# A graph-and-attention kernel on eight cores: bf16 low products, finer key copies, a shared last mixture, and idle transposes in the feed-forward stage

## The edit

In self-attention the fp16 pair `Vh` goes; the low products read the first 65 columns of `Vb`, that is the two leading bf16 parts and the column of ones. The copies into `KS` are made in four pieces along the nodes instead of two. In the last mixture GpSimd multiplies expert 1 and adds `SX`, while VectorE does the others; the addition of `SX` at the start of the feed-forward stage is gone. The feed-forward weights are loaded by SyncE during the main block of self-attention. TensorE gets 56 transposes of the identity behind the last turn, and groups of 10 to 32 between the steps of the feed-forward stage; their results are not read. The two turns of the feed-forward stage use transposes instead of products with the identity. ScalarE does one Sqrt of one column at the start of the stage.

```diff
-        Vh = k.sb(outer, "sa_Vh", [P, NT, H, ONE + 1], F16)
...
-            HALVES = 2
+            PIECES = 4
...
-                    for w in range(HALVES):
-                        sp.wait_ge(low_done, E + (w + 1) * NC // HALVES)
-                        cols = slice(w * N // HALVES, (w + 1) * N // HALVES)
+                    for w in range(PIECES):
+                        sp.wait_ge(low_done, E + (w + 1) * NC // PIECES)
+                        cols = slice(w * N // PIECES, (w + 1) * N // PIECES)
                         for h in range(H):
                             for i, part in enumerate((khi, klo, khi)):
                                 sp.dma_start(KS[i * DH:(i + 1) * DH, h, cols], part[h * DH:(h + 1) * DH, cols]).then_inc(moved_in, 16)
...
-                            nc.scalar.activation(Vh[:, tiles, :, 0:DH], heads(pv[:, c % VS]), ACT.Copy).then_inc(vhis, 1)
...
-                        dve.tensor_tensor(Vh[:, tiles, :, DH:ONE], heads(pv[:, c % VS]), Vh[:, tiles, :, 0:DH],
-                                          ALU.subtract).then_inc(rests, 1)
...
+                @block.sync
+                def _(sp):
+                    fw.load(sp, a)
...
+                    pool.wait_ge(weighed, 1)
+                    pool.tensor_tensor(by_head(tmp[:, 1]), ATT[:, 1::E, :, 0:DH], weight(1), ALU.mult).then_inc(mixed, 1)
+                    pool.wait_ge(mixed, 1)
+                    plain = tmp[:, 1].rearrange("p t h d -> p t (h d)")
+                    pool.tensor_tensor(plain, plain, SX[:], ALU.add).then_inc(mixed, 1)
...
-                            mm = nc.tensor.matmul(po[0:ONE + 1, o:OWN], Vh[:, 2 * j + i, g // E], Pl[:, u % PSL, i, o:OWN], start=False,
+                            mm = nc.tensor.matmul(po[0:ONE + 1, o:OWN], Vb[:, 2 * j + i, g // E, 0:ONE + 1], Pl[:, u % PSL, i, o:OWN], start=False,
                                                   stop=(j == PJ - 1 and i == 1), skip_group_check=True)
...
+                    for i in range(56):
+                        nc.tensor.transpose(pm[:, 0, 0:P], k.ident[:], k.ident[:])
...
+                    dve.sem_inc(weighed, 1)
+                    ch.link(dve.tensor_tensor(by_head(tmp[:, 0]), ATT[:, 0::E, :, 0:DH], weight(0), ALU.mult))
+                    for e in (2, 3):
+                        ch.link(dve.tensor_tensor(by_head(mixed_in), ATT[:, e::E, :, 0:DH], weight(e), ALU.mult))
+                        ch.link(dve.tensor_tensor(tmp[:, 0], tmp[:, 0], mixed_in, ALU.add))
+                    dve.wait_ge(mixed, 2)
+                    ch.link(dve.tensor_tensor(mixed_in, tmp[:, 0], tmp[:, 1], ALU.add))
...
-                        ch.link(dve.tensor_tensor(by_head(tmp[:, min(e, 1)]), ATT[:, e::E, :, 0:DH], weight, ALU.mult))
-                        if e > 0:
-                            ch.link(dve.tensor_tensor(mixed_in if e == E - 1 else tmp[:, 0], tmp[:, 0], tmp[:, 1], ALU.add))
...
+    def load(self, sp, a):
+
+        for i, name in enumerate(("ln_g", "ln_b", "fnorm_g", "fnorm_b")):
+            sp.dma_start(self.ln[:, i], a[name].rearrange("(o n) -> o n", o=1).broadcast_to([P, F_DH])).then_inc(self.loaded, 16)
+        sp.dma_start(self.b2[:], a["fc2_b"].rearrange("(o n) -> o n", o=1).broadcast_to([P, F_DH])).then_inc(self.loaded, 16)
+        sp.dma_start(self.W1[:], a["fc1B"]).then_inc(self.loaded, 16)
+        sp.dma_start(self.W2[:], a["fc2B"]).then_inc(self.loaded, 16)
+        sp.dma_start(self.b1[:], a["fc1b"]).then_inc(self.loaded, 16)
+        sp.dma_start(self.fg[:], a["fgate_wT"]).then_inc(self.loaded, 16)
...
-            @block.sync
-            def _(sp):
-                for i, name in enumerate(("ln_g", "ln_b", "fnorm_g", "fnorm_b")):
-                    sp.dma_start(ln[:, i], a[name].rearrange("(o n) -> o n", o=1).broadcast_to([P, F_DH])).then_inc(loaded, 16)
-                sp.dma_start(b2[:], a["fc2_b"].rearrange("(o n) -> o n", o=1).broadcast_to([P, F_DH])).then_inc(loaded, 16)
-                sp.dma_start(W1[:], a["fc1B"]).then_inc(loaded, 16)
-                sp.dma_start(W2[:], a["fc2B"]).then_inc(loaded, 16)
-                sp.dma_start(b1[:], a["fc1b"]).then_inc(loaded, 16)
-                sp.dma_start(fg[:], a["fgate_wT"]).then_inc(loaded, 16)
...
-                pe.wait_ge(loaded, 16 * 9)
+                def engage(n):
+
+                    for i in range(n):
+                        nc.tensor.transpose(ph[:, 1, 0:P], k.ident[:], k.ident[:])
...
-                        mm = nc.tensor.matmul(pt[:, u % 2, t * P:(t + 1) * P], FN[:, c * CT + t], k.ident[:], start=(t == 0),
-                                              stop=True, skip_group_check=True)
+                        mm = nc.tensor.transpose(pt[:, u % 2, t * P:(t + 1) * P], FN[:, c * CT + t], k.ident[:])
                     mm.then_inc(turned, 1)
 
+                engage(32)
+                pe.wait_ge(std_in, 1)
+                engage(32)
+                pe.wait_ge(scaled, 1)
+                engage(10)
+                pe.wait_ge(loaded, 16 * 9)
...
                         nc.tensor.matmul(ph[:, i % 2], W1[:], FT[:, i * CW:(i + 1) * CW], start=True, stop=True).then_inc(hid, 1)
+                        engage(10)
...
+                engage(32)
+                pe.wait_ge(centred, QP + 1)
+                engage(12)
+                pe.wait_ge(std_in, 2)
+                engage(12)
+                pe.wait_ge(scaled, QP + 1)
+                engage(10)
...
+                nc.scalar.activation(std[:, 0:1], k.ones[:, 0:1], ACT.Sqrt)
...
-                ch.link(dve.tensor_tensor(MIX[:], MIX[:], SX[:], ALU.add))
```

More of the change, by code:

```diff
@@ L741, in build @@
         with ExitStack() as ctx:
+            fw = Forward(k, ctx)
             SX = k.sb(ctx, "sa_SX", [P, OT_N, D], F32)
             MIX = k.sb(ctx, "sa_MIX", [P, OT_N, D], F32)
-            stage_self_attention(k, a, SX, MIX)
-            stage_feed_forward(k, a, SX, MIX)
+            stage_self_attention(k, a, SX, MIX, fw)
+            stage_feed_forward(k, MIX, fw)
         stored = k.sem("stored")
@@ L1519, in _, with stage_self_attention @@
                             mm.then_inc(out_done, 1)
-def stage_self_attention(k, a, SX, MIX):
+def stage_self_attention(k, a, SX, MIX, fw):
     nc = k.nc
@@ L1611, in _ @@
                 def _(sp):
-                    sp.wait_ge(filled, 6)
+                    sp.wait_ge(filled, 5)
                     n = 0
@@ L1634, in _ @@
                 def _(pool):
-                    for n, (m, value) in enumerate(((ident16[:], 0.0), (Vb[:, :, :, ONE:ONE + 1], 1.0), (Vh[:, :, :, ONE:ONE + 1], 1.0),
-                                                    (ones_row[:], 1.0), (NP[ONE:ONE + 1], 1.0))):
+                    for n, (m, value) in enumerate(((ident16[:], 0.0), (Vb[:, :, :, ONE:ONE + 1], 1.0), (ones_row[:], 1.0), (NP[ONE:ONE + 1], 1.0))):
                         pool.memset(m, value).then_inc(filled, 1)
@@ L1640, in _ @@
                                        pattern=[[-1, P]], channel_multiplier=1).then_inc(filled, 1)
-                    pool.wait_ge(filled, 6)
+                    pool.wait_ge(filled, 5)
                     pool.wait_ge(low_done, E)
@@ L1670, in _ @@
                         if c >= VS:
-                            pe.wait_ge(rests, 2 * (c - VS + 1))
+                            pe.wait_ge(rests, c - VS + 1)
                         for t in range(CT):
@@ L1699, in _ @@
                             nc.scalar.activation(Vb[:, tiles, :, 0:DH], heads(pv[:, c % VS]), ACT.Copy).then_inc(vhis, 1)
-                            nc.scalar.activation(Vh[:, tiles, :, 0:DH], heads(pv[:, c % VS]), ACT.Copy).then_inc(vhis, 1)
                         if c >= 1:
                             tiles = slice((c - 1) * CT, c * CT)
-                            act.wait_ge(rests, 2 * c)
+                            act.wait_ge(rests, c)
                             nc.scalar.activation(Vb[:, tiles, :, DH:ONE], rest[:, (c - 1) % 2], ACT.Copy).then_inc(vmids, 1)
@@ L1725, in _ @@
                         tiles = slice(c * CT, (c + 1) * CT)
-                        dve.wait_ge(vhis, 2 * c + 2)
+                        dve.wait_ge(vhis, c + 1)
                         if c >= 2:
@@ L1757, in stage_self_attention @@
             rds, steps = k.sem("sa_rds"), k.sem("sa_steps")
-            e_in, e_out = k.sem("sa_exp_in"), k.sem("sa_exp_out")
+            e_in, e_out, weighed, mixed = k.sem("sa_exp_in"), k.sem("sa_exp_out"), k.sem("sa_weighed"), k.sem("sa_mixed")
             lows_pool, lows_dve = k.sem("sa_lows_pool"), k.sem("sa_lows_dve")
@@ L1800, in first_query, with weight @@
                 return 2 * j * QSTEP
+            by_head = lambda x: x.rearrange("p t h d -> p h t d")
+            def weight(e):
+                return lg[:, :, :, e].rearrange("p t h -> p h t").unsqueeze(3).broadcast_to([P, H, OT_N, DH])
             with nc.Block() as block:
+                @block.sync
+                def _(sp):
+                    fw.load(sp, a)
                 @block.gpsimd
```

(24 more changed lines are left out.)

## What the kernel has to compute

```python
x = x + L0_gnn(layernorm(x), adj)          # graph attention over 4096 nodes
x = x + L0_ffn(layernorm(x))               # shared MLP and 4 experts, top 2
x = x + L1_gnn(layernorm(x), adj)          # two-head masked attention
x = x + L1_ffn(layernorm(x))               # the part below, as (b, s, 128)
# L1_ffn
sx = einsum('bsh,ndh->bnsd', x, hl_w) + hl_b
q, k, v = per head n and expert e: sx @ wq, sx @ wk, sx @ wv
att = softmax(q k^T * d**0.5 + causal)
qkv = where(sx == 0, 0, att @ v)
out = concatenate the four experts
gs = softmax(out @ gate_w + gate_b)        # over the 4 experts
mixed = sum over e of out[e] * gs[e]
hn = layernorm(mixed + resid)              # groups of 32
hx = relu(where(fx == 0, 0, fx @ fc1_w.T + fc1_b)); hx = where(fx == 0, 0, hx @ fc2_w.T + fc2_b)
hx = layernorm(hx + fx)
fg = softmax(fout @ fgate_w.T)             # over the 4 heads
result = fout * fg
```

## Baseline

| | |
|---|---|
| time, median of 3 runs | 1750.47 us (1748.07 to 1750.85) |
| the profiled execution's own time | 1751.66 us |
| its span, slowest core (core 3) | 1749.8 us |
| busy share of the span | PE 91%, DVE 68%, ACT 55%, POOL 62% |
| granted TensorE clock, mean of core 3 | 0.956 |
| granted clock, 1690 to 1710 us | 0.81 |
| granted clock, 1710 to 1730 and 1730 to 1750 us | 0.50 and 0.50 |
| busy share of the DMA engines, 1347 to 1355 us | 0.90, at 211 GB/s |

### Profiler output for the unedited kernel

One profiled execution on the slowest core, in us unless ns is written; L12 is line 12 of the kernel. 1 busy time (PEld: TensorE's weight loads), 2 busy tenths in 40 slices (PEclk: granted clock), 3 DMA queues, 4 the chain that ended last, 5 costly groups with the idle time before them and its releaser, 6 DMA issues. The chain is left out here.

```text
span 1749.8 us, 35089 instructions; the slowest of 8 cores (1742.1 to 1749.8 us)
## 1 busy us (share of the span) xinstructions
PE 1590.9 (91%) x13700; PEld 1015.5 (58%) x13700; DVE 1181.7 (68%) x2413; ACT 958.3 (55%) x1537; POOL 1088.3 (62%) x998
## 2 busy tenths in 40 slices
PE   5799999989979999999999999999987799999882
PEld 5799999975434444454445454545544366666651
DVE  4799999865669566555555655564116788888864
ACT  3455555556866455656665666565536344444441
POOL 0588788843530466777777777777864366666660
PEclk9899999987989899999999999999999799999995
DMA  8877677302210123323232323231004000000000
GB/s 253 266 210 211 196 206 205 98 18 94 86 46 20 38 97 109 97 85 109 85 109 80 103 84 109 82 107 43 1 5 129 16 1 1 1 1 1 1 1 11
DMA packets 49772, 149.57 MB, mean 85 GB/s; under 512 B 9877, under 2 KB 14037, under 8 KB 49350
## 3 DMA queue, kind: packets, MB, share of 16 engines
q1 hardware_dynamic: 48934, 145.72, 27.3%
q0 software_dynamic: 672, 1.61, 0.4%
HBM read 141.86 MB, written 0.26 MB: 81 GB/s over the span
## 5 line engine op out<-in xcount | busy, mean ns | idle before, releaser
L1232 POOL TENSOR_TENSOR ga_probs_lo<-ga_probs 128x512 f16<-128x512 f32 x512 | 528.3, 1054 | 248.6 <-ACT ga_probs L1365 248.1
L1365 ACT ACTIVATE ga_probs<-ga_pt 128x512 f32<-128x512 f32 x512 | 306.1, 598 | 292.4 <-PE ga_pt L1466 279.7
L1243 DVE CUSTOM_DVE_ANT_0 ga_junk<-ga_pm,ga_nm 128x1024 bf16<-128x1024 f32 x256 | 313.1, 1223 | 217.8 <-PE ga_pm L1425 177.3
L448 POOL TENSOR_TENSOR gat_logits<-gat_logits,gat_nm 128x512 f32<-128x512 f32 x192 | 261.6, 1385 | 109.6 <-DVE gat_logits L497 109.1
L1769 POOL TENSOR_TENSOR sa_probs_lo<-sa_probs 128x1024 f16<-128x1024 f32 (+2 forms) x192 | 216.5, 1141 | 125.0 <-ACT sa_probs L1895 124.5
L588 PE MATMUL gat_po<-gat_V,gat_probs 128*128 128x129 f32 x2048 | 263.4, 280 | 0.0
L1895 ACT ACTIVATE sa_probs<-sa_pt 128x1024 f32<-128x1024 f32 (+15 forms) x256 | 159.8, 625 | 177.7 <-PE sa_pt L1840 176.3
L588 PEld LDWEIGHTS gat_po<-gat_V,gat_probs 128*128 128x128 f32 x2048 | 247.7, 193 | 4.4 <-ACT gat_probs L549 1.3
L1466 PEld LDWEIGHTS ga_pt<-ga_minus,ga_nm 128*128 128x128 bf16 x2048 | 158.4, 97 | 124.1 <-issue 2.2
L1478 PE MATMUL ga_poA<-ga_probs,ga_V 128*128 128x512 bf16 x512 | 199.5, 390 | 0.2
L1466 PE MATMUL ga_pt<-ga_minus,ga_nm 128*128 128x128 bf16 x2048 | 198.9, 219 | 0.0
(11 more groups left out here) (371 smaller groups left out, 2729.4 us busy)
## 6 DMA issues: line engine op xcount, KB each, us to landing
gat_adj<-in_adjT SPq DMA_DIRECT2D x128, 512.0 KB, 5.1
ga_adj<-in_adj SPq DMA_DIRECT2D x128, 512.0 KB, 3.6
in2T<-in_inlayer2T SPq DMA_DIRECT2D x2, 1024.0 KB, 12.5
sa_KS<-sa_khi SPq DMA_DIRECT2D x16, 128.0 KB
sa_QS<-sa_qhi POOLq DMA_DIRECT2D x8, 128.0 KB, 3.6
sa_KS<-sa_klo SPq DMA_DIRECT2D x8, 128.0 KB
sa_causA<-in_causal_rows SPq DMA_DIRECT2D x1, 512.0 KB
sa_QS<-sa_qlo POOLq DMA_DIRECT2D x4, 128.0 KB, 4.0
```

The lines of the kernel that those rows point to most:

```text
L448: pool.tensor_tensor(L[:, u % LS], L[:, u % LS], NM[:, c % 2, j], ALU.add).then_inc(masked, 1)
L1232: pool.tensor_tensor(Pl[:, n % PSL], Pr[:, n % PSL], high(n), ALU.subtract).then_inc(lows, 1)
L1243: dve.tensor_tensor_reduce(junk[:], pm[:, i % 2], NM[c % 2][:, q // 4, keys], 1.0, -2 * BIG, ALU.subtract, ALU.max, mx[:, c % 2, h, q // 4 ...
L1365: nc.scalar.activation(Pr[:, n % PSL], pt[:, n % 2], ACT.Exp).then_inc(probs, 1)
```

## Measured

Slower: a run takes 0.56% more time than it did.

The changed kernel takes 1760.51 us (median of 6 runs, 1758.27 to 1761.98), against 1750.47 us before: a ratio of 1.0056, 95% interval 1.0046 to 1.0066. It is about 10 us slower.

A forecast was written before the change was run, and what follows sets the result against it. The kernel was taken as a chain of stages closed by barriers, each counting by what ends last in it. Tail -8, low products 0, value chunks 0 and key copies +12 gave +4 us, 1754.5 us, range 1743 to 1761 us.

The forecast's parts named there:

- the tail: Last mixture, residual sum, weight loads and feed-forward stage: predicted to take 8 us less.
- the preparation of self-attention: Key copies go from 24 to 48 at about 0.6 us per issue whatever the bytes: main block opens some 12 us later.
- pointed the other way: Key copies: transfers set the 0.62 us period, half the bytes take half; kernel 1742.5 us; chance of over 0.2% faster 0.29.
- The first term of the tail: Last mixture to first scaling: two VectorE passes of 0.69 us less, Sqrt table and loads ahead, 3.2 us gained.
- The clock term: Feed-forward stage: if idle transposes hold the clock up, five TensorE groups of 2.06 to 2.09 us give about 5 us.
- The two terms of zero: Low products with bf16 for fp16, and one copy and one subtraction less per value chunk in the preparation: 0 each.

## Looking back

### Why the prediction was right or wrong

The direction was right, and the measured 1760.5 us lies inside the range of 1743 to 1761 us, at its very edge. The expected size, +4 us, was too small by 6 us: the tail (last mixture and feed-forward stage) was said to give 8 us and gave 5, and the preparation of self-attention was said to cost 12 us and cost 14.6.

**The main cause is the number of key copies.** SyncE takes 0.63 us from one issue to the next for a copy of 64 KB and 0.62 us for one of 128 KB, so 48 copies hold it 32.6 us instead of 17.7, and a barrier stands behind them. With two pieces put back alone in the changed kernel the stretch is 17.6 us again and the time 1747.3 us; with four pieces put alone into the kernel before it is 32.6 us and the time 1771.7 us. The prediction read this from the twelve copies of 32 KB into `sa_NP`, which took 0.75 us each to issue, and called the DMA engines nearly idle meanwhile. That holds for their first 5 us, with the engines 14% busy; over all twelve the engines were 38% busy, mostly with copies that GpSimd had issued, and SyncE's own queue took 12%. The engines were 90% busy during the 128 KB copies, which pointed the other way and was a coincidence of two limits: with copies of 256 KB the transfers set the pace, at 1.2 us per copy, that is 0.60 us per 128 KB.

The Trainium skill, DMA: Bandwidth & Descriptors, section "Issuing engines are not separate DMA queues", calls the time a sequencer needs to initiate a DMA "usually small relative to the DMA itself". By the trace that does not hold for copies of 64 KB over 32 partitions: issue 0.59 us; the two-piece kind moved 128 KB per 0.62 us with the engines 90% busy, so half of it would keep them about 0.3 us, which is an estimate.

**The size of that loss was off by a subtraction.** The prediction took 17.6 us, as measured, from 30 us, worked out as 48 times the steady period. The measured stretch holds about 2.8 us of slow first issues (17.7 - 24 x 0.62), while GpSimd's copies kept the DMA engines busy (97% in those 5 us), and about 2 us of them come in the changed kernel too: its first two issues took 1.69 and 1.62 us. The 24 additional issues alone make 24 x 0.63 = 15.1 us, against 14.8 measured.

**The first term of the tail failed.** The step said that two of VectorE's passes less, the loads ahead and the Sqrt table ahead give 3.2 us. They gave 1.5. Loads and table together gave 2.1 us (no run parts them). The mixture gave nothing, and its stretch grew by 0.6 us: two of VectorE's six passes took 1.62 and 1.65 us instead of 0.69 beside GpSimd. With all eight passes on VectorE the stretch took 11.49 us instead of 12.04. Each of the two ended 0.55 us after the GpSimd pass that ran beside it, as if it had waited for it. The Trainium skill, SBUF — State Buffer, section "Who interferes with whom", says that a VectorE operation with two SBUF inputs contends with a GpSimd operation that reads SBUF, and that the ports which they share are an exclusive lock. The trace agrees for those two passes, with 0.93 and 0.96 us lost.

**The clock term had the right mechanism and was too large, and two things beside it were missed.** The idle transposes were to hold the clock up, and the stage's five TensorE groups (two turns, two products, the gate product) to give about 5 us by that. From the start of the first turn on the stage shrank by 2.4 + 3.4 = 5.8 us. With all idle transposes left out the granted clock was 0.50 to 0.53 and the two products took 2.09 us each, and this part of the stage was still 2.1 us shorter than before the change: a turn of four transposes takes 1.10 us at half clock, where eight products took 2.06. So the clock gave 3.7 us, and the use of transposes, which the prediction did not price, gave 2.1. Nor was the clock held without a break: it had fallen to 0.50 when the idle block of the feed-forward stage began, in spite of the 56 transposes behind the last turn, and was back at 1.00 only in the second half of that block. What the 56 are worth alone was not tried.

The second thing missed is a cost: the first two waits between the idle groups were already fulfilled when TensorE came to them, so 74 transposes ran as one block of 10.8 us, and the first real turn, which stands behind them in TensorE's queue, waited 2.45 us. With 32 fewer it waited 0.15 us, and the product behind it still took 1.13 us. The tail adds up as 1.5 + 3.7 + 2.1 - 2.3 = 5.0 us. That the tail came within 3 us of its forecast is in part luck, as the two effects without a price, 2.1 and -2.3 us, nearly cancel.

**The two terms of zero were right.** The low products were to take the same time with bf16 parts as with fp16 ones, and the main block takes 339.5 us with either. The lighter value chunks of the preparation were to give nothing: they end 23.8 instead of 26.7 us after the first copy into `sa_NP`, 2.9 us sooner, but they were never last, and nothing came of it.

### What to carry to other kernels

Before a transfer is cut finer, look at what its issue costs on the queue: find copies of the same kind but other sizes, and compare the time between issues with the share of the DMA engines. In this case the first piece could not start sooner and the queue had no room, so four pieces lost 14.8 us against two, while one piece was about as good as two. Idle work that keeps up the clock must end before the real work is due: waits between its groups part them only where they are still open when the engine comes to them, so look in the trace how much of it runs as one block. An engine that helps is no help where it slows the one that it relieves: read the passes that run side by side, not their count. And where a change makes the same work in fewer instructions and also raises the clock, a run without the second is needed to tell their gains apart.

### What the runs showed that was not expected

SyncE's issue time of these copies, 32 partitions of one SBUF tensor to 32 of another, does not fall with the bytes: 0.59 us at 128 and at 64 KB, 0.75 with its gap at 32 KB, while a load from HBM over 128 partitions takes 0.43 us (all four in these traces). Why a copy of 32 partitions from SBUF to SBUF costs more to issue than a load was not tried. Nor was it tried to issue part of the copies from another engine, which would show whether the limit is SyncE's own.

With two pieces the rest of the change is worth its 5 us: the median span of a die's four cores was then 1739.6 us, against 1745.0 us before.

Loading the feed-forward weights early cost nothing that can be seen: nine issues of 0.43 us stand in the first 4.2 us of the main block, and this block's length did not change.
